# Cross-attention and quantized feed-forward: 32-bit probabilities transposed once on TensorE and split into a 16-bit pair as they leave PSUM, softmax in two key blocks, K, Q and V as scaled 16-bit pairs

### What does this kernel compute?

```python
# x (4, 256, 512), ctx (4, 1601, 512); 32 query heads, 4 key/value heads, head dimension 128
def xattn(latents, context, Wq, Wk, Wv, Wo):
    hidden = concatenate([context, latents], axis=1)            # 1857 keys
    q = (latents @ Wq).reshape(b, 256, 4, 8, 128)
    k = (hidden @ Wk).reshape(b, 1857, 4, 128)
    v = (hidden @ Wv).reshape(b, 1857, 4, 128)
    scores = einsum('bqhgd,bkhd->bhgqk', q, k) / sqrt(128)
    attn = softmax(scores.astype(float32), axis=-1)
    out = einsum('bhgqk,bkhd->bqhgd', attn, v)
    return out.reshape(b, 256, 32 * 128) @ Wo
x = x + xattn(layernorm(x), ctx, Wq, Wk, Wv, Wo)
x = x + ffn(layernorm(x), ...)   # int8-like quantized SwiGLU, hidden 256; rounding makes it sensitive
```

### Which lines change?

The 16-bit split of the probabilities before the transposes is gone. The exponentials stay unnormalized in 32 bits, `probs`, for two groups; one 32-bit transpose a unit and chunk (60 a group, 120 of 16 bits before) brings them to PSUM, a chunk now one bank. ScalarE writes the hi half from PSUM to SBUF as 16 bits (times 2^14), VectorE the lo half, from the same bank. Transposes are issued singly, one behind each matmul of scores or products. The keys are treated as two blocks (1024 and 833), each with a minimum, exponentials and PSUM accumulation of its own; GpSimd works out the factors that join the blocks, a DRAM round trip spreads them over the partitions, VectorE applies them as it takes `out_acc`, twice a group, and GpSimd adds the blocks. K, Q and V are 16-bit hi/lo pairs scaled by their largest absolute values: `project` stores K and V unsplit in 32 bits with their maxima, finds a maximum of `wq`, and stores Q as pairs; the attention splits K and V for the next key/value head with ScalarE and VectorE while it works on the present one. The attention's loop over groups is unrolled, the dummy matmuls of the first group (`keep_warm`) are gone, 5 instead of 6 pieces of `wo` are loaded early, and the output stage multiplies by the scale of V.

```diff
                     act.wait_ge(q_done, 2 * h + (4 + half + 1))
-                    nc.scalar.activation(qrows[:, par, half * 512:(half + 1) * 512], op[:, 2 * par + half, :], ACT.Copy, scale=-SCALE).then_inc(q_taken, 1)
...
+            def lo_of_q(h, t, par):
+                for half in range(2):
+                    dve.wait_ge(qh_taken, 2 * h + (half + 1))
+                    nc.vector.scalar_tensor_tensor(out=qrows[:, par, 2 * half:2 * half + 2, LO, :], in0=op[:, 2 * par + half, :].rearrange("p (b n) -> p b n", b=2),
+                                                   scalar=sh.q_fit[:], in1=qrows[:, par, 2 * half:2 * half + 2, HI, :],
+                                                   op0=ALU.mult, op1=ALU.subtract).then_inc(q_taken, 1)
...
-STEPS_G = CHUNKS
+ALL = GROUPS * UNITS
+HEAD = 16
+HALF = 8
+PT, TB = 6, 3
+TURNS = ((0, 1, 2), (2, 0, 2), (1, 1, 2), (1, 1, 2))
...
+            def turn(m, u):
+                g, c = m // CHUNKS, m % CHUNKS
+                if u == 0:
+                    if c == 0:
+                        pe.wait_ge(ea_done, UNITS * (g + 1))
+                    if c == HALF:
+                        pe.wait_ge(eb_done, UNITS * (g + 1))
+                    wait(pe, lo_done, m - TB + 1)
+                n = rows_of(c)
+                ins = nc.tensor.transpose(tb[0:n, m % TB, u * P:(u + 1) * P], pf[:, UNITS * (g % 2) + u, c * P:c * P + n], ident[:])
+                if u == UNITS - 1:
+                    ins.then_inc(t_done, 1)
...
+            def scores(n, pieces, turned):
+                u, g, j = n % UNITS, n // UNITS, n // HEAD
+                q = sh.q16[:, g % 2, u // 2].rearrange("p (h n) -> p h n", h=2)
+                done = 0
+                for piece in pieces:
+                    lo, cols = 512 * (piece % 2), min(512, KCOLS - 512 * piece)
+                    for k, (a, b) in enumerate(PAIRS):
+                        last = nc.tensor.matmul((sa, sb_)[piece // 2][:, lo:lo + cols], q[:, a, (u % 2) * P:(u % 2 + 1) * P],
+                                                ks[:, j % 2, b, 512 * piece:512 * piece + cols], start=k == 0, stop=k == 2)
+                        if piece == pieces[-1] and k == 2:
+                            last.then_inc(a_done if pieces[0] == 0 else b_done, 1)
+                        if done < UNITS * len(turned):
+                            turn(turned[done // UNITS], done % UNITS)
+                        done += 1
+                turn_after(turned, done)
...
+                    pe.wait_ge(lo_done, m + 1)
+                    if c == 0:
+                        if g % UNITS == 0:
+                            pe.wait_ge(v_lo, VSTEPS * (j + 1))
+                        wait(pe, b_taken, g)
+                    if c == HALF:
+                        pe.wait_ge(a_taken, g + 1)
+                    for k, (a, b) in enumerate(PAIRS):
+                        last = nc.tensor.matmul(oacc[:], vs[0:n, j % 2, a, c, :], pt[0:n, m % PT, b, :],
+                                                start=c in (0, HALF) and k == 0, stop=c in (HALF - 1, CHUNKS - 1) and k == 2)
+                        if k == 2:
+                            last.then_inc(pv_done, 1)
+                        if done < UNITS * len(turned):
+                            turn(turned[done // UNITS], done % UNITS)
+                        done += 1
+                turn_after(turned, done)
+            def slot(i, u):
+                n, m = UNITS * i + u, first_turn(i, u)
+                in_a, in_b, beside = TURNS[u]
+                if i < GROUPS:
+                    if u == 0:
+                        pe.wait_ge(q_ld[i % 2], 16 * (i // 2 + 1))
+                        if i % UNITS == 0:
+                            pe.wait_ge(k_lo, KSTEPS * (i // UNITS + 1))
+                    wait(pe, ea_done, n)
+                    scores(n, (0, 1), chunks(m, in_a))
+                    wait(pe, eb_done, n)
+                    scores(n, (2, 3), chunks(m + in_a, in_b))
+                else:
+                    turn_after(chunks(m, in_a + in_b), 0)
+                products(chunks(m - PV_LAG, in_a + in_b + beside), chunks(m + in_a + in_b, beside))
             pe.wait_ge(id_made, 2)
...
-                wait(pe, e_done, lin(g, STEPS_G, c + 1 - TB))
+            for i in range(GROUPS + 1):
                 for u in range(UNITS):
-                    for part, src in ((HI, ph), (LO, pl)):
-                        last = nc.tensor.transpose(tb[0:n, c % TB, part * 512 + u * P:part * 512 + (u + 1) * P],
-                                                   src[:, g.par, u, c * P:c * P + n], ident[:])
-                last.then_inc(t_done, 1)
...
+            def hi_part(m):
...
+                n = rows_of(m % CHUNKS)
+                act.wait_ge(t_done, m + 1)
+                wait(act, pv_done, m - PT + 1)
+                nc.scalar.activation(pt[0:n, m % PT, HI, :], tb[0:n, m % TB, :], ACT.Copy, scale=P_SCALE).then_inc(hi_done, 1)
...
+            def exps_a(n):
+                g, u = n // UNITS, n % UNITS
...
+                act.wait_ge(ashift_done, n + 1)
+                if u == 0:
+                    wait(act, t_done, CHUNKS * (g - 2) + HALF)
+                    wait(act, part_done, g - 1)
+                nc.scalar.activation(pf[:, n % (2 * UNITS), 0:1024], sa[:], ACT.Exp, bias=shift[:, g % 2, u, 0:1], scale=sh.score_scale[:, B + n // (HEAD * KVH):B + n // (HEAD * KVH) + 1],
+                                     accum_out=sums[:, g % 2, u, 0:1]).then_inc(ea_done, 1)
...
+                        act.wait_ge(k_ld, 16 * j)
+                    wait(act, b_done, HEAD * (j - 1))
+                nc.scalar.activation(ks[:, j % 2, HI, cols], sh.kraw[:, cols], ACT.Copy, scale=sh.k_fit(j // KVH)).then_inc(k_hi, 1)
...
+                    return
+                dve.wait_ge(a_done, n + 1)
+                nc.vector.tensor_reduce(mins[:, n % 2, 0:1], sa[:], AX.X, ALU.min).then_inc(amin_done, 1)
+                dve.wait_ge(amin_done, n + 1)
+                if u == 0:
+                    wait(dve, apart_done, g - 1)
+                nc.vector.tensor_scalar(shift[:, g % 2, u, 0:1], mins[:, n % 2, 0:1], sh.score_scale[:, n // (HEAD * KVH):n // (HEAD * KVH) + 1], None,
+                                        ALU.mult).then_inc(ashift_done, 1)
...
+                n = rows_of(m % CHUNKS)
+                dve.wait_ge(hi_done, m + 1)
+                nc.vector.scalar_tensor_tensor(out=pt[0:n, m % PT, LO, :], in0=tb[0:n, m % TB, :], scalar=P_SCALE, in1=pt[0:n, m % PT, HI, :],
+                                               op0=ALU.mult, op1=ALU.subtract).then_inc(lo_done, 1)
...
+                dve.wait_ge(r_ld[g % 2], 16 * (g // 2 + 1))
+                wait(dve, o_st[g % 2], 16 * (g // 2))
+                dve.wait_ge(pv_done, CHUNKS * g + HALF)
+                nc.vector.tensor_tensor(oa[:, g % 2].rearrange("p (u q) -> p u q", u=UNITS), oacc[:].rearrange("p (u q) -> p u q", u=UNITS), factors(g, 0),
+                                        ALU.mult).then_inc(a_taken, 1)
+            def take_b(g):
+                if not 0 <= g < GROUPS:
+                    return
+                wait(dve, o_added, g - 1)
+                dve.wait_ge(pv_done, CHUNKS * g + CHUNKS)
+                nc.vector.tensor_tensor(ob[:, g % 2].rearrange("p (u q) -> p u q", u=UNITS), oacc[:].rearrange("p (u q) -> p u q", u=UNITS), factors(g, 1),
+                                        ALU.mult).then_inc(b_taken, 1)
...
+            def group(i):
+                n, m = UNITS * i, CHUNKS * (i - 1) - LO_LAG
+                lo_part(m)
+                lo_part(m + 1)
+                least_a(n)
+                lo_part(m + 2)
+                least_b(n)
+                lo_part(m + 3)
+                lo_part(m + 4)
+                row_inverse(i - 1)
+                take_b(i - 2)
+                least_a(n + 1)
+                lo_part(m + 5)
+                lo_part(m + 6)
+                least_b(n + 1)
+                next_operands(i, 0)
+                lo_part(m + 7)
+                lo_part(m + 8)
+                next_operands(i, 1)
+                least_a(n + 2)
+                lo_part(m + 9)
+                next_operands(i, 2)
+                least_b(n + 2)
+                lo_part(m + 10)
+                lo_part(m + 11)
+                next_operands(i, 3)
+                take_a(i - 1)
+                lo_part(m + 12)
+                least_a(n + 3)
+                lo_part(m + 13)
+                least_b(n + 3)
+                lo_part(m + 14)
             for par in range(2):
-                dve.sem_inc(o_st[par], 16)
-            dve.wait_ge(pad_zero, 1)
...
-            def lo_part(i, u):
-                dve.wait_ge(hi_done, lin(i, 4, u + 1))
-                nc.vector.scalar_tensor_tensor(out=pl[:, i.par, u, :], in0=pf[:, u % 2, :], scalar=rk[:, u % 2:u % 2 + 1],
-                                               in1=ph[:, i.par, u, :], op0=ALU.mult, op1=ALU.subtract).then_inc(lo_done, 1)
...
```

(191 more changed lines are left out.)

584 lines of the change are left out of this document (277 added, 307 removed).

### What does the profiler show before the change?

The page is one execution under the profiler, slowest core; times in us unless marked ns, Lnnn a source line. Parts: engine busy times, 40 slices in busy tenths (PEclk is TensorE's granted clock), DMA queues, the critical chain, the costliest instruction groups (busy, mean ns, idle before and its releaser), DMA issues.

```text
span 2605.1 us, 49291 instructions
## 1 busy us (share of the span) xinstructions
PE 2534.3 (97%) x16994; PEld 2082.6 (80%) x16994; DVE 1992.9 (77%) x2810; ACT 1724.3 (66%) x2473; POOL 107.4 (4%) x123
## 2 busy tenths in 40 slices
PE   8999999979999999999999999999999999998996
PEld 6888878858888888888888888888888888887774
DVE  4334411179999999999999999999999999975776
ACT  4333222338888888888888888888888888884231
POOL 1000001140000000000000000000000000002100
PEclk9999999989999999999999999999999999999997
DMA  8676556431111202111121111202111120106331
GB/s 283 213 246 215 187 148 195 147 105 40 56 49 49 69 26 79 45 49 57 37 79 39 55 49 49 69 25 79 45 49 57 37 79 20 46 22 216 101 93 33
DMA packets 154957, 230.45 MB, mean 88 GB/s; under 512 B 13412, under 2 KB 111748, under 8 KB 154916
## 3 DMA queue, kind: packets, MB, share of 16 engines
q1 hardware_dynamic: 144388, 192.54, 22.7%
q0 software_dynamic: 10528, 37.37, 4.6%
HBM read 133.36 MB, written 96.52 MB: 88 GB/s over the span
## 4 chain that ended last, share of the span: by engine, by line
PE 72%; DVE 4%; DMA 2%; issue 1%; ACT 1%; POOL 0%; SPq 0%; DVEq 0%; ACTq 0%; POOLq 0%
PE out_acc L829 27%; PE scores L852 24%; PE probs_t_psum L842 17%; PE attn_acc L1439 4%; DMA raw_area<-heads_scratch 2%; DVE piece_mins L938 1%; DVE probs_lo L962 1%; PE gate_up_psum L1413 1%; DVE probs_hi L958 1%; DVE o_split L1378 0%; PE down_psum L1426 0%; ACT o_split L1225 0%; PE q_t_psum L1403 0%; DVE abs_max L1290 0%; DVE work L1295 0%
## 5 line engine op out<-in xcount | busy, mean ns | idle before, releaser
L900 ACT ACTIVATE probs_t<-probs_t_psum 128x1024 fp32r<-128x1024 f16 (+1 forms) x960 | 933.0, 1029 | 267.0 <-PE probs_t_psum L842 267.0
L829 PE MATMUL out_acc<-probs_t,values_area 128*128 128x512 f32 (+1 forms) x2880 | 798.4, 410 | 0.0
L852 PE MATMUL scores<-keys_area,queries_area 128*128 (+1 forms) x3072 | 698.9, 376 | 18.6 <-ACT probs L909 12.8
L852 PEld LDWEIGHTS scores<-keys_area,queries_area 128*128 128x128 f32 x3072 | 573.7, 190 | 147.0 <-ACT probs L909 14.3
L938 DVE TENSOR_REDUCE piece_mins<-scores 128x1 f32<-128x1024 f32 (+2 forms) x768 | 567.7, 795 | 114.6 <-PE scores L852 114.6
L909 ACT ACTIVATE probs<-scores,row_shift 128x1024 f32<-128x1024 f32 (+1 forms) x512 | 525.9, 1033 | 73.6 <-DVE row_shift L943 73.6
L829 PEld LDWEIGHTS out_acc<-probs_t,values_area 128*128 128x128 f32 (+1 forms) x2880 | 503.1, 189 | 85.5
L962 DVE SCALAR_TENSOR_TENSOR probs_lo<-probs,row_factor,probs_hi 128x1858 f16<-128x1858 f32 x256 | 555.6, 2170 | 9.0
L842 PE MATMUL probs_t_psum<-ident,probs_hi 128*128 128x128 f16 (+1 forms) x3840 | 489.8, 221 | 0.3 <-ACT probs_t L900 0.3
L842 PE MATMUL probs_t_psum<-ident,probs_lo 128*128 128x128 f16 (+1 forms) x3840 | 484.2, 219 | 0.0
L842 PEld LDWEIGHTS probs_t_psum<-ident,probs_hi 128*128 128x128 f16 (+1 forms) x3840 | 366.6, 99 | 97.9 <-issue 70.9
(11 more groups left out here) (156 smaller groups left out, 1770.4 us busy)
## 6 DMA issues: line engine op xcount, KB each, us to landing
keys_area<-keys_scratch SPq DMA_DIRECT2D x32, 929.0 KB, 6.0
values_scratch<-wo_area SPq DMA_DIRECT2D x56, 512.0 KB
keys_scratch<-wo_area SPq DMA_DIRECT2D x48, 512.0 KB
values_area<-values_scratch SPq DMA_DIRECT2D x64, 384.0 KB, 3.3
queries_scratch<-q_rows SPq DMA_DIRECT2D x32, 512.0 KB, 2.9
queries_area<-queries_scratch SPq DMA_DIRECT2D x64, 256.0 KB, 2.7
heads_scratch<-out_rows SPq DMA_DIRECT2D x64, 256.0 KB, 2.0
raw_area<-heads_scratch SPq DMA_DIRECT2D x64, 256.0 KB, 2.7
```

What stands on the lines that cost most here:

```text
L829: last = nc.tensor.matmul(oacc[:], vs[0:n, c, a, :], pt[0:n, c % PT, b, :], start=c == 0 and k == 0, stop=c == CHUNKS - 1 and k == 2)
L852: last = nc.tensor.matmul(sc[:, n, 0:cols], qs[i.par][:, u // 2, a, (u % 2) * P:(u % 2 + 1) * P], rhs, start=k == 0, stop=k == 2)
L900: nc.scalar.activation(pt[0:n, c % PT].rearrange("p h n -> p (h n)"), tb[0:n, c % TB, :], ACT.Copy).then_inc(e_done, 1)
```

### How fast was the old version?

| | |
|---|---|
| time, median of three runs | 2603.2 us |
| span of the profiled execution | 2605.1 us, its own time by the profile |
| TensorE (PE) busy | 2534.3 us, 97% |
| PE weight loads (PEld, beside PE) | 2082.6 us, 80% |
| VectorE (DVE) busy | 1992.9 us, 77% |
| ScalarE (ACT) busy | 1724.3 us, 66% |
| GpSimd (POOL) busy | 107.4 us, 4% |
| PE, DVE, ACT busy from 620 to 1220 us (600 us) | 600.00, 549.70, 494.75 us |
| the same from 1220 to 1820 us (600 us) | 600.00, 550.82, 495.67 us |
| granted clock in those two stretches | 1.00, 1.00 |
| the chain that ended last, by line | PE out_acc L829 27%, PE scores L852 24%, PE probs_t_psum L842 17%, PE attn_acc L1439 4% |

### What happened to the run time?

Change in run time: -5.3%.

The changed kernel took 2467.66 us (median of four runs, 2465.84 to 2468.11) against 2605.18 us before: a ratio of 0.9472, 95% interval 0.9459 to 0.9486. The profiled execution has a span of 2466.5 us (before: 2605.1 us).

What follows compares the result with a forecast made beforehand. TensorE was taken to bound the attention: 2.4 us less a group, 157 us in 64 groups, less some 15 us given back at the edges, made 2460 us, 8 times in 10 between 2390 and 2570.

Steps and rivals of the forecast that it cites:

- TensorE bounds the attention: Middle stretches of the attention: TensorE is busy in all 600 us of both, at full clock.
- the transposes' pace: Attention's long matmuls: 16-bit operands reach 0.42 ns a column, so a score costs 0.197 us and a product 0.217 us.
- one 32-bit transpose costs what two 16-bit ones cost: Attention's transposes: 120 of 16 bits cost 6.5 us a group, 60 of 32 bits 6.6 us, a wash.
- The step that failed first: Attention before: a unit takes 7.26 us, a group 29.05 us, 64 groups 1859 us.
- The floor of 25.9 us after: Attention after: without the 32-bit matmuls' surcharge TensorE needs 25.9 us a group, 3.1 us less.
- The step that failed second: Attention after: two in-order engines at over 90% will not mesh without waits, so a group takes 26.6 us, not 25.9.
- The 24.2 us: VectorE's load a group after: minima 8.9, lo halves 10.4, output takes 1.4, shifts some 2, K and V splits 1.4 us.
- The fear: Attention after: TensorE and VectorE, each over 90% busy, wait for each other with three chunk banks and held score halves.
- 2.4 us a group forecast: Attention: a group becomes 2.4 us shorter, to 26.6 us, waits included.
- 157 had been forecast: Attention's 64 groups: 2.4 us less each, 157 us in all.
- the 15 us given back at the edges: Attention's start (first K and V splits, no warming matmuls) and the output's later weight loads lose some 15 us.

### Why was the prediction right, and where two of its steps failed?

The kernel became 138 us faster (2605.18 to 2467.66 us), and the main cause is that the long matmuls of the attention got 16-bit operands. With K, V, Q and the transposed probabilities made 16-bit pairs in the kernel before, its softmax and its transposes left as they were, and of the rest only the moved buffers and later first loads that this brings, it took 2484.5 us against 2607.65: 123 us less, where the whole change brought 138 us (ratios 0.9538 and 0.9472). There, six products (matmuls of probabilities with V) took 1.30 us instead of 1.49 and twelve scores 2.37 instead of 2.53, and a group (two heads, the period that the attention repeats 64 times) shrank from 27.92 to 25.97 us. Most of the 1.95 us is the pace of long matmuls in a row (a product 0.216 us instead of 0.234); an estimated 0.4 us is the first product behind 16-bit transposes, which held the next for 0.32 us with 32-bit operands, eight times a group.

- That TensorE bounds the attention was right: from 1220 to 1820 us it is busy in 600.00 of 600 us before and after.
- That 16-bit operands would bring the long matmuls to the transposes' pace, 0.217 us for 512 columns, was right: 0.216 us measured. The Trainium skill (TensorE: Matmul & The Clock Gate, section Back-to-back issue gap) gives 216 ns for an isolated matmul of 512 columns; the trace has that figure in a sustained row. The 131 ns that the Trainium skill gives there for a sustained row is not what these traces show. The weight loads of the long matmuls took 98 ns with 16 bits and 188 with 32; the Trainium skill (TensorE: Matmul & The Clock Gate, section Weight-path perf modes) says that the fast weight load is on for 128 weights that are not FP32, and the trace agrees that 16-bit loads are shorter. Whether the load or the 32-bit columns made a product slow was not separated.
- That one 32-bit transpose costs what two 16-bit ones cost was right: 0.109 us against 2 × 0.055. Halving their number gained nothing in TensorE's time.
- The step that failed first: a group before was put at 29.05 us, four times the 7.26 us of one unit (the scores of 128 query rows, and the transposes and products of some chunks of 128 keys). The unit that was read has four chunks, so four of them have 16, but a group has only 15; the trace has 27.92 us. The floor of 25.9 us after was right (25.76), so the gain at the floor was 2.16 us a group and not 3.1.
- The step that failed second: 0.7 us of waits a group, because two engines at over 90% would not mesh (by the forecast's own figures TensorE, and VectorE with 24.2 us a group; ScalarE was put at some 20). VectorE was at 89% and ScalarE at 72%, and the group has hardly any wait. The 24.2 us were a sum of durations; these do sum to 24.4 us a group after, but neighbours overlap in the trace, and VectorE is busy 22.9 us of 25.76. The fear was not empty: with the changed kernel's transposes in blocks instead of between the long matmuls, waits for the exponentials lengthened a group to 26.27 us and the kernel to 2505.56 us. So the order keeps waits out; it does not make the matmuls cheaper.
- That the time came within 8 us of the forecast is in good part luck. The two errors nearly cancelled (2.4 us a group forecast, 2.16 measured in the steady middle). Between the first and the last transposes only 126.2 us were won where 157 had been forecast, and the 15 us given back at the edges did not come: the edges gained 12.4 us. The attention's first scores were indeed late, 8.6 us behind the last matmul of the projections instead of 2.8, but from the first scores to the first transposes took 27.5 us instead of 43.2. Before, both splits over all keys stood on VectorE between the row minima of one unit and the next, and the minima started 8.3 to 9.1 us apart (540.44, 549.06, 557.35, 566.43 us); after, without the splits, they started 5.5 to 5.9 us apart (539.95, 545.57, 551.42, 556.89 us).
- What the softmax in two blocks, the split on leaving PSUM and the 32-bit transposes bring beside the operands is the rest: 2484.5 to 2467.66 us across the two comparisons, of which 25.97 to 25.76 us a group makes some 13 us. None of the three was run by itself. They lower VectorE's load in the window from 585 us (16-bit operands alone) to 534 us; that would matter if TensorE's floor fell further, which was not tried.

### What carries over to other kernels?

When an engine is busy in every microsecond of a stretch, sum its instructions from start to start, by kind and over one whole period that repeats, not over one unit of it: that sum gave the time after to within 0.2 us a group, and the large errors were a period counted with one chunk too many and waits that did not come. Three matmuls of 16-bit pairs do the work of three with 32-bit halves and, here, start 13% closer together in runs of six behind transposes (0.216 us against 0.248); fewer but wider transposes are no gain. Where to put short instructions between long ones is a question of when their consumers can start: transposes put between the long matmuls cost 159 us with 32-bit operands and 23 us with 16-bit ones in one kernel, and saved 38 us in another.

### What did the runs show of the hardware that was not expected?

- A 32-bit product right behind a 16-bit transpose costs more than in a row: 0.32 us to the next start instead of 0.234, and 480 ns instead of 396 in its median duration, 159 us in the whole kernel where nearly every product stands so. With 16-bit operands there is no such border (379 ns in either order).
- VectorE waits for GpSimd. In the changed kernel, GpSimd splits five pieces of the output weights during the attention, and each time TensorE stood still for 1.3 to 1.5 us, 7 us in all. The timeline of after around the first of them:

```profile
649.89 0.75 DVE L1101 SCALAR_TENSOR_TENSOR keys_pair<-fresh_area,scales_inverse,keys_pair 128x512 f16<-128x512 f32 x1 [0.36 <-ACT keys_pair L980]
...
651.92 2.36 POOL L786 TENSOR_TENSOR keys_area<-raw_area,keys_area 128x1024 fp32r<-128x1024 f32 x1
...
651.94 0.68 DVE L1067 SCALAR_TENSOR_TENSOR probs_t<-probs_t_psum,probs_t 128x512 f16<-128x512 f32 x1
...
652.54 2.29 DVE L1101 SCALAR_TENSOR_TENSOR keys_pair<-fresh_area,scales_inverse,keys_pair 128x512 f16<-128x512 f32 x1
...
656.65 0.33 PE L861 MATMUL probs_t_psum<-ident,probs 128*128 128x128 f32 x1 [1.43 <-DVE probs_t L1067]
```

  The same VectorE operation, with both inputs in SBUF, took 0.75 us alone and 2.29 us beside GpSimd's (2.1 to 2.3 in all five), and TensorE then had no free PSUM bank for the next chunk of transposes. The lo half between them, with one input in PSUM, took its usual 0.68 us beside GpSimd's. In the kernel before, the first group had met the same: its split of the probabilities took 4.17 us beside GpSimd's, and 2.15 us in the middle of the attention.

```profile
544.03 3.15 POOL L725 TENSOR_TENSOR wo_area<-raw_area,wo_area 128x1024 fp32r<-128x1024 f32 x1
...
544.97 4.17 DVE L962 SCALAR_TENSOR_TENSOR probs_lo<-probs,row_factor,probs_hi 128x1858 f16<-128x1858 f32 x1
```

  The Trainium skill (Trainium Architecture — The Big Picture, section What this means for kernel authors) calls the port pair that the two share an exclusive lock; the trace agrees.
- The 32-bit matmuls of the Q projection, untouched by the change, start closer together where `x_t` is a tile of its own (after: 525.2 − 350.9 us for 767 steps, 0.227 us each) than where it lay in `wo_area` (before: 529.1 − 350.1 us, 0.233 us each). The kernel before with 16-bit operands, which moves that tile too, has 0.227 us, and the one with only the order changed has 0.233. That is 4.7 us of the gain; its cause was not looked for.
